# A recurrence in 64 steps with the first half's later layers laid beside it: folding the h operand, Newton columns for the norms, and some 60 small units placed by name

## The chip, the cores and the metric

The kernel runs on the 8 cores of one Trainium2 chip, each core with 4 of the 32 sequences and no traffic between cores. The time is device microseconds of the slowest core. A core has a matmul engine (PE), a vector engine (DVE), a scalar engine (ACT), a general engine (POOL) and a queue engine for transfers (SP). Each runs its own instructions in order and waits on semaphores for the others, so an instruction that waits holds up everything written behind it on its engine.

## The reference

Four pairs of layers on `x` of 32x64x128, each added to `x` after a layer norm without weights (cut to what matters here):

```
x = x + attention0(norm(x), ctx)       # 16 heads of 8
x = x + gelu_ffn(norm(x))              # rank 32, width 512
x = x + recurrence(norm(x), ctx)       # 64 steps, one behind the other
x = x + moe1(norm(x))                  # top 1 of 8, and a shared expert
x = x + mlstm(norm(x), ctx)            # 4 heads, normed by head at its end
x = x + quantised_conv_ffn(norm(x))    # two ternary products, a 3-tap convolution
x = x + sampled_attention(ctx, norm(x))
x = x + moe2(norm(x))                  # top 2 of 8
_layernorm(x): (x - mean) / sqrt(var + eps)

step(h, c, attn):                      # of the recurrence
  gates = concat(x_t, attn) @ W_ih.T + h @ W_hh.T + biases
  i, f, g, o = split(gates)
  c = sigmoid(f) * c + sigmoid(i) * tanh(g);  h = sigmoid(o) * tanh(c)
  alpha = softmax((h @ Wq.T) . context)
  attn = tanh(concat(alpha . context, h) @ Wout.T + b_out)   # also the output
```

## The kernel before

`x` lies as 128 features by 256 tokens (4 sequences of 64). The recurrence is the spine. Everything before it that its first 16 tokens need is done first; the attention and the gelu layer of the other 48 tokens run beside steps 1 to 13; packs for the later layers are prepared beside steps 17 to 23; from step 33 on the later layers of the first 33 tokens (`RANGE_A[0]`) run beside the rest of the steps. After the last step come, interleaved by `side_by_side`, the sampled attention of the first half and the later layers of the second half, and at the end the second sampled attention and the last mixture over all tokens.

What runs beside the steps is written as Python generators, one for each engine, that yield a slot number before each unit of work. A step has three thirds: `meanwhile(3 * t)`, `meanwhile(3 * t + 1)` and `meanwhile(3 * t + 2)` are called at three places among the step's own instructions, and `in_thirds` puts all units there whose slot is due. On PE the thirds are ahead of the scores (L643), ahead of the softmax sum (L656) and behind the context product (L663). On DVE they stand behind `l_hp` (L681), behind the reciprocal `l_rcp` (L684) and behind the last transposition `l_yt` (L689). On ACT they are ahead of the exponential (L697), ahead of the tanh of `attn` (L699) and behind it. Since the engines run in order, a unit that takes longer than the gap it stands in moves the step.

PE also issues products whose result nobody reads: `FILL_BEFORE` of them ahead of the scores and `FILL_AFTER` behind the context product (`l_fill`, L625, 128x384 bf16), each group only where PE has no unit due in that third (`pending`).

The end of a step in the old order is: context product on PE into PSUM, then on DVE `l_y` = product * `l_rcp` + `l_hp` (L688) and its transposition `l_yt` (L689), then on ACT the tanh into `l_attn` (L699), then on PE the four products of `l_attn` with the gates' weights (L631), then ACT's tanh of the gates (L693). `l_hp` is h times the h-half of `Wout`, plus `b_out`, copied out of PSUM.

A norm (`ln_tensor`, `ln_scalar`, `ln_vector`) is: centre on PE, square on ACT, mean on PE over 128 partitions for every column, square root on ACT (L165), reciprocal (L168) and product (L173) on DVE over all columns. Sqrt is in another function table of ACT than tanh and exp, so an ACT_TABLE_LOAD stands ahead of it and another ahead of the next tanh or exp. There are seven norms beside the steps: two in the gelu part (steps 10 and 13), and `norm4`, `norm5`, `heads5`, `norm6`, `norm7` (steps 34, 46, 54, 55, 60). The Ln in `l5_scalar` (L1086) costs two loads as well, and the gelu two.

Of the kernel before, what the change touches and what calls it, by code (L numbers as in the profile page):

```python
# [76 lines left out]
def build(nc, w, mask, out):  # L77
    ctx = ExitStack()
    with ctx:
# [339 lines left out]
        def early_tensor(pe, part):  # L419
# [31 lines left out]
            for which in (1, 2):  # L451
                yield at + 1
                pe.wait_ge(x_done, done(part, which))
                yield from ln_tensor(pe, at + 1, 2 * part + which, x_bt[:, :, t0:t1], B * (t1 - t0))
                if part == 0:
                    a1_project_rest(pe, 3 + 2 * which)
                if which == 1:
                    yield from f2_tensor(pe, at + 3, part)
# [1368 lines left out]
```

## Time and profile before

| what | value |
| --- | --- |
| median of 3 runs | 586.66 us (585.77 to 587.26) |
| the profiled execution's own time | 586.85 us |
| its span on the slowest core (core 3) | 585.3 us; the eight cores 575.0 to 585.3 |
| busy share | PE 72%, PE weight loads 45%, DVE 49%, ACT 31%, POOL 6% |
| `attn` of the first step, of the last step | 51.8 us, 415.1 us |

Every engine's share is an average over parts with different limits. PE's share counts the products that nobody reads. The start of the tanh L699 marks the steps: 63 steps from 51.8 to 415.1 us, 5.77 us each on average, and 170.2 us behind the last.

### The profile page before, as it was taken

How to read it: one execution, taken by the hardware profiler on the slowest of the kernel's cores; microseconds unless marked ns; L12 is line 12 of the kernel's file. 1: busy time of each engine (PE TensorE's matmuls, PEld its weight loads, DVE VectorE, ACT ScalarE, POOL GpSimd, SP SyncE). 2: the span in 40 equal slices, each digit the busy share in tenths (PEclk: the TensorE clock that was granted, in tenths of full speed). 3: DMA queues.
4: the chain of work that ended last, by engine and by line, in shares of the span. 5: the costliest groups of instructions: out<-in, count | busy, mean ns of one | idle time of the engine just before them, and what ended most of it. 6: DMA issues, size and time to landing. Idle time of an engine off the chain costs nothing.

```text
span 585.3 us, 17355 instructions; the slowest of 8 cores (575.0 to 585.3 us)
## 1 busy us (share of the span) xinstructions
PE 420.3 (72%) x7402; PEld 265.9 (45%) x7402; DVE 284.7 (49%) x1112; ACT 182.7 (31%) x596; POOL 35.5 (6%) x61
## 2 busy tenths in 40 slices
PE   3667876687768887678877984777698843464597
PEld 2555443353434443345543542443477722352366
DVE  1325546434455444565553545564545455334644
ACT  2044343443212222422234125323324333143011
POOL 1710006300020000000000000000000000000000
PEclk9977676667968999798995656677769555556889
DMA  8001322223320000000000000000000000000000
GB/s 239 12 2 38 79 88 62 62 63 77 108 64 2 3 2 3 3 2 3 2 2 2 1 3 2 2 1 3 1 0 3 1 1 0 1 2 1 1 1 9
DMA packets 3820, 13.92 MB, mean 24 GB/s; under 512 B 544, under 2 KB 672, under 8 KB 3488
## 3 DMA queue, kind: packets, MB, share of 16 engines
q1 hardware_dynamic: 3744, 12.82, 7.8%
q8 instruction: 59, 0.97, 0.7%
q14 instruction: 17, 0.14, 0.1%
HBM read 12.68 MB, written 0.13 MB: 22 GB/s over the span
## 4 chain that ended last, share of the span: by engine, by line
PE 50%; DVE 26%; ACT 16%; issue 6%; DMA 1%; DVEq 0%; SPq 0%; ACTq 0%
PE ps L625 9%; PE ps L631 4%; ACT l_p L697 4%; PE ps L643 4%; PE ps L804 4%; PE ps L663 3%; PE ps L813 3%; PE ps L791 3%; DVE l_pt L683 3%; ACT L165 3%; DVE l_nmax L680 2%; DVE ln_r L168 2%; PE ps L224 2%; DVE l_uv L674 2%; PE ps L617 2%
## 5 line engine op out<-in xcount | busy, mean ns | idle before, releaser
L625 PE MATMUL ps<-l_fill 128*128 128x384 bf16 x330 | 84.7, 394 | 1.6 <-DVE m_l L927 1.3
L625 PEld LDWEIGHTS ps<-l_fill 128*128 128x128 bf16 x330 | 30.6, 110 | 34.7 <-issue 23.9
L674 DVE SCALAR_TENSOR_TENSOR l_uv<-l_tt 128x64 f32<-128x64 f32 x64 | 16.0, 250 | 56.2 <-ACT l_tt L693 55.8
L699 ACT ACTIVATE l_attn<-l_yt 128x4 f32<-128x4 f32 x64 | 13.2, 205 | 86.2 <-DVE l_yt L689 86.2
L697 ACT ACTIVATE l_p<-ps,l_nmax 128x65 f32<-128x65 f32 x64 | 20.3, 317 | 56.9 <-DVE l_nmax L680 56.8
L643 PE MATMUL ps<-l_cq,l_hm 128*4 128x64 f32 x512 | 21.0, 239 | 23.4 <-DVE l_hm L679 23.2
L656 PE MATMUL ps<-l_sum,pack_lstm 128*4 128x1 f32 x512 | 13.7, 166 | 31.5 <-ACT l_p L697 31.3
L631 PE MATMUL ps<-pack_lstm,l_attn 128*4 128x128 f32 x504 | 31.1, 328 | 6.8 <-ACT l_attn L699 6.5
L617 PE MATMUL ps<-pack_lstm,xn 128*4 128x128 f32 x512 | 33.1, 342 | 0.0
L680 DVE TENSOR_REDUCE l_nmax<-ps 128x1 f32<-128x65 f32 x64 | 14.4, 225 | 36.5 <-PE ps L643 36.5
L168 DVE RECIPROCAL ln_r<-ln_r 128x132 f32<-128x132 f32 (+5 forms) x16 | 16.8, 1052 | 31.1 <-ACT ln_r L165 31.1
L693 ACT ACTIVATE l_tt<-ps 128x96 f32<-128x96 f32 x64 | 16.1, 251 | 49.3 <-PE ps L631 48.4
L656 PEld LDWEIGHTS ps<-l_sum,pack_lstm 128*4 128x4 f32 x512 | 7.2, 85 | 52.7 <-ACT l_p L697 52.6
L663 PE MATMUL ps<-l_cw,l_pt 128*4 128x32 f32 x1024 | 21.1, 206 | 11.3 <-DVE l_pt L683 7.5
L653 PE MATMUL ps<-pack_lstm,l_hm 128*4 128x128 f32 x504 | 28.9, 306 | 0.0
L695 ACT ACTIVATE l_tc<-l_ct 128x4 f32<-128x4 f32 x64 | 13.1, 205 | 50.3 <-DVE l_ct L676 50.3
L791 PE MATMUL ps<-mx_hid,pack_moe 128*128 128x132 f32 (+2 forms) x108 | 23.2, 343 | 4.5 <-DVE mx_hid L855 4.5
L804 PE MATMUL ps<-mx_xn,pack_moe 128*128 128x132 f32 (+2 forms) x108 | 26.1, 373 | 0.0
L683 DVE STREAM_TRANSPOSE l_pt<-l_p 128x64 f32<-128x64 f32 x64 | 15.6, 244 | 21.1 <-ACT l_p L697 20.6
L813 PE MATMUL ps<-mx_xw,pack_moe 128*128 128x132 f32 (+2 forms) x108 | 25.6, 367 | 0.0
L892 ACT ACTIVATE mx_th<-ps 128x264 f32<-128x264 f32 (+2 forms) x27 | 12.1, 450 | 39.8 <-PE ps L804 39.8
L688 DVE SCALAR_TENSOR_TENSOR l_y<-ps,l_rcp,l_hp 128x32 f32<-128x32 f32 x64 | 16.0, 250 | 15.6 <-PE ps L663 15.3
(311 smaller groups left out, 826.7 us busy)
## 6 DMA issues: line engine op xcount, KB each, us to landing
pack_moe<-in_moe SPq DMA_DIRECT2D x16, 433.0 KB, 3.5
pack_lstm<-in_lstm SPq DMA_DIRECT2D x1, 1586.5 KB, 13.7
pack_attn<-in_attn SPq DMA_DIRECT2D x1, 1048.5 KB, 8.6
pack_mid<-in_mid SPq DMA_DIRECT2D x2, 485.5 KB, 3.5
pack_mid<-in_mid SPq DMA_DIRECT2D x2, 485.0 KB, 3.6
pack_first<-in_first SPq DMA_DIRECT2D x1, 448.0 KB, 3.4
pack_ffn<-in_ffn SPq DMA_DIRECT2D x1, 402.5 KB, 9.7
out_x<-pack_first SPq DMA_DIRECT2D x1, 128.0 KB, 1.7
```

Source lines behind the costliest of these rows:

```text
L168: begin(nc.vector.reciprocal(ln_r[:, 0:cols], ln_r[:, 0:cols]).wait_op(ln_std, n + 1, GE))
L617: nc.tensor.matmul(g[32 * j:32 * j + B], xn[:, t:TOK:T], w_x[:, j, :], start=True, stop=False)
L625: nc.tensor.matmul(ps[:, SC, 128:128 + FILL], l_fill16[:, 0:128], l_fill16[:, 0:FILL], start=True, stop=True)
L631: mm = nc.tensor.matmul(g[32 * j:32 * j + B], l_attn[:, t - 1, :], w_a[:, j, :], start=False, stop=True)
L643: mm = nc.tensor.matmul(score[32 * j:32 * j + B, 0:T], l_hm[:, cut(j, B)], l_cq[:, cut(j, T)], start=False, stop=True)
L653: nc.tensor.matmul(g[32 * j:32 * j + B], l_h, w_h[:, j, :], start=False, stop=False)
L663: mm = nc.tensor.matmul(ctxt[t % 2][32 * j:32 * j + B], l_pt[:, 32 * k:32 * k + B], l_cw[:, k, cut(j, 32)], start=k == 0, stop=k == 1)
L683: nc.vector.transpose(l_pt[:, :], l_p[:, 0:T]).wait_op(l_exp_ready, t + 1, GE).then_inc(l_pt_ready, 1)
L697: nc.scalar.activation(l_p[:, :], score, ACT.Exp, bias=l_nmax[:, :], accum_out=l_sum[:, :]).wait_op(l_max_ready, t + 1, GE).then_inc(l_exp ...
L791: mm = nc.tensor.matmul(ps[:, MIX_OUT, 0:cols], weight("down", e, k), mx_hid[i % 2][:, cut(k, cols)], start=i == 0 and k == 0, stop=i == l ...
L804: mm = nc.tensor.matmul(ps[:, GATE_BANK[i % 2], cut(k, cols)], weight("gate", e, k), mx_xn[:, 0:cols], start=True, stop=True)
L813: mm = nc.tensor.matmul(ps[:, up_bank[i % ahead], cut(k, cols)], weight("up", e, k), mx_xw[i % 2][:, 0:cols], start=True, stop=True)
```

## The change

1. **Folded h operand.** `hpart` is now 4 products of 128 columns with a column of h spread over 32 rows, so that every row of a sequence's context table sees the same h part. DVE adds it to the context table (`l_ch` = `l_cw` + hpart, 128x256, in place of `l_hp`, 128x32; `b_out` is in `l_cw` from the start). The softmax sums to one, so the context product over `l_ch`, times `l_rcp`, is the whole argument of the tanh. ACT takes that tanh straight from PSUM with `scale=l_rcp`, and DVE's transposition writes `l_attn` (now 32 wide). `l_y` on DVE is gone, and the order is PE, ACT, DVE, PE.
2. **Norms of the steps.** `lnc_*` puts the tokens on partitions: the sum of squares is a product with one column, so the variance is 66x2 numbers (66x8 for the heads). DVE adds eps, POOL makes the inverse root by an integer guess and two Newton rounds (9 dependent instructions), PE spreads it back over 128 partitions, ACT copies, DVE multiplies. No Sqrt and no reciprocal over 132 columns. POOL also takes the Ln of the mlstm as a series of 17 dependent instructions (`l5_log_gpsimd`). In the layers behind the recurrence the old form stays.
3. **Small units.** `units_beside` names each piece of the later layers and its third; the mixture has a body of its own for it (`ms_*`). Work that stood in one third of each step now stands in all three, and reaches further: the last pieces have slots 192 to 196, where the steps end at 191, so they run right behind the last step, ahead of everything else.
4. `FILL_AFTER` is 3 in place of 5. DVE's first third stands now between `l_hm` and `l_nmax`, ahead of the maximum.

```
-            nc.vector.tensor_tensor(l_hp[:, :], hpart[t % 2], v["b_out"], ALU.add)...
-            meanwhile(3 * t)
+            nc.vector.tensor_tensor(l_ch[:, :, :], l_cw[:, :, :], spread(hpart[t % 2], 1, 2), ALU.add)...
...
-            nc.vector.scalar_tensor_tensor(l_y[:, :], ctxt[t % 2], l_rcp[:, :], l_hp[:, :], ALU.mult, ALU.add)...
-            nc.vector.transpose(l_yt[:, :], l_y[:, :])...
+            nc.vector.transpose(l_attn[:, t, :], l_y[:, :])...
...
-            nc.scalar.activation(l_attn[:, t, :], l_yt[:, 0:B], ACT.Tanh)...
+            act.wait_ge(l_rcp_ready, t + 1)
+            nc.scalar.activation(l_y[:, :], ctxt[t % 2], ACT.Tanh, scale=l_rcp[:, :])...
...
-        L_TOTAL, FILL, FILL_BEFORE, FILL_AFTER = 72, 384, 4, 5
+        L_TOTAL, FILL, FILL_BEFORE, FILL_AFTER = 72, 384, 4, 3
...
+            pstep(pool, nc.gpsimd.tensor_scalar(y.bitcast(I32), var.bitcast(I32), -0.5, GUESS, ALU.mult, ALU.add))
+            for k, (inner, outer) in enumerate(NEWTON):
+                pstep(pool, nc.gpsimd.tensor_tensor(t, y, var, ALU.mult))
+                pstep(pool, nc.gpsimd.tensor_tensor(t, t, y, ALU.mult))
+                pstep(pool, nc.gpsimd.tensor_scalar(t, t, inner, outer, ALU.mult, ALU.add))
+                ins = nc.gpsimd.tensor_tensor(y, t, y, ALU.mult)
...
+            norm = (2, (0,)), (1, (1,))
+            put("norm4", *norm)
+            items = [(third, ((name, i),)) for i in range(1, len(ITEMS)) for third, name in ((0, "gate"), (1, "product"), (2, "up"))]
+            put("mix4", (2, ("first",)), (0, ("best",)), (1, ("hot",)), (2, ("up0",)), *items, (0, ("last",)), (1, ("add",)))
```

DVE in a quiet step of the old kernel, with nothing beside it (names as in the text above):

```order
L680 TENSOR_REDUCE l_nmax<-ps 128x1
L681 TENSOR_TENSOR l_hp<-ps,pack_lstm 128x32
L683 STREAM_TRANSPOSE l_pt<-l_p 128x64
L684 RECIPROCAL l_rcp<-ps 128x1
L688 SCALAR_TENSOR_TENSOR l_y<-ps,l_rcp,l_hp 128x32
L689 STREAM_TRANSPOSE l_yt<-l_y 128x32
```

The same place in the changed kernel:

```order
L748 TENSOR_REDUCE l_nmax<-ps 128x1
L749 TENSOR_TENSOR l_ch<-l_cw,ps 128x256
L750 STREAM_TRANSPOSE l_pt<-l_p 128x64
L751 RECIPROCAL l_rcp<-ps 128x1
L753 STREAM_TRANSPOSE l_attn<-l_y 128x32
```

One instruction behind the context product has gone from DVE, and the one between maximum and transposition has grown from 32 to 256 columns.

PE in a step of the mixture in the old kernel (L804 gate, L785 weight spread, L813 up, L791 down), from the scores to the next gates:

```order
L643 MATMUL ps<-l_cq,l_hm 4x64 x4
L648 MATMUL ps<-pack_lstm,l_hm 4x32 x4
L653 MATMUL ps<-pack_lstm,l_hm 4x128 x4
L656 MATMUL ps<-l_sum,pack_lstm 4x1 x4
L663 MATMUL ps<-l_cw,l_pt 4x32 x8
L804 MATMUL ps<-mx_xn,pack_moe 128x132 x2
L785 MATMUL ps<-mx_wrow,mx_pick 128x132
L813 MATMUL ps<-mx_xw,pack_moe 128x132 x2
L791 MATMUL ps<-mx_hid,pack_moe 128x132 x2
L631 MATMUL ps<-pack_lstm,l_attn 4x128 x4
```

And in the changed kernel (L982 gate, L999 spread, L989 up, L1002 down; L698 is the gates' product):

```order
L707 MATMUL ps<-l_colmask,l_rowmask 32x65 x4
L982 MATMUL ps<-mx_xn,pack_moe 128x132 x2
L1002 MATMUL ps<-mx_hid,pack_moe 128x132
L710 MATMUL ps<-l_cq,l_hm 4x64 x4
L715 MATMUL ps<-pack_lstm,l_hm 32x128 x4
L720 MATMUL ps<-pack_lstm,l_hm 4x128 x4
L1002 MATMUL ps<-mx_hid,pack_moe 128x132
L723 MATMUL ps<-l_sum,pack_lstm 4x1 x4
L730 MATMUL ps<-l_ch,l_pt 4x32 x8
L989 MATMUL ps<-mx_xw,pack_moe 128x132 x2
L999 MATMUL ps<-mx_wrow,mx_pick 128x132
L698 MATMUL ps<-pack_lstm,l_attn 4x128 x4
```

Seven products in a row ahead of the next gates have become three, one and three, and the four fills that stood ahead of the scores in these steps are not issued any more, since a unit is due in that third.

PE where the mlstm's running sum is made (L1231 takes POOL's `l_logf`, L1219 are scores), in the changed kernel:

```order
L707 MATMUL ps<-l_colmask,l_rowmask 32x65 x4
L1231 MATMUL ps<-l_logf,pack_mid 128x8
L1219 MATMUL ps<-l_xn,l_k 128x66
L710 MATMUL ps<-l_cq,l_hm 4x64 x4
L715 MATMUL ps<-pack_lstm,l_hm 32x128 x4
```

It stood behind the context product of a step, and stands now in the first third of step 47, ahead of that step's scores.

## Rows read from the trace of the kernel before

**Rows 1.** The page's chain of work that ended last, shares of the span.

```profile
PE 50%; DVE 26%; ACT 16%; issue 6%; DMA 1%; DVEq 0%; SPq 0%; ACTq 0%
```

**Rows 2.** Windows (from:to us, length, busy us of each engine, PE clock): parts, quiet steps.

```profile
51.80:138.30 86.50, 64.32 (x1168) 36.16 (x1169) 43.49 (x173) 34.76 (x123) 17.19 (x24) 0.68 0.26 71
138.30:231.50 93.20, 72.60 (x1557) 36.98 (x1555) 45.68 (x229) 21.97 (x115) 3.38 (x4) 0.91 0.13 36
190.80:231.50 40.70, 32.04 (x731) 16.32 (x729) 18.78 (x99) 10.45 (x55) 0.00 (x0) 1.00 0.01 3
231.50:415.10 183.60, 139.96 (x2583) 82.00 (x2582) 96.19 (x428) 61.76 (x236) 0.00 (x0) 0.78 0.01 2
415.10:585.30 170.20, 112.04 (x1139) 85.58 (x1137) 83.14 (x232) 49.13 (x94) 0.00 (x0) 0.67 0.01 2
```

**Rows 3.** Timeline of a quiet step (start, length, instruction, idle before).

```profile
217.28 0.97 PE L625 MATMUL ps<-l_fill 128*128 128x384 bf16 x5
217.34 0.25 DVE L688 SCALAR_TENSOR_TENSOR l_y<-ps,l_rcp,l_hp 128x32 f32<-128x32 f32 x1 [0.21 <-PE ps L663]
...
217.87 0.21 ACT L699 ACTIVATE l_attn<-l_yt 128x4 f32<-128x4 f32 x1 [1.24 <-DVE l_yt L689]
218.18 0.40 PE L631 MATMUL ps<-pack_lstm,l_attn 128*4 128x128 f32 x8
...
220.62 0.18 DVE L681 TENSOR_TENSOR l_hp<-ps,pack_lstm 128x32 f32<-128x32 f32 x1
...
221.18 0.25 DVE L683 STREAM_TRANSPOSE l_pt<-l_p 128x64 f32<-128x64 f32 x1 [0.37 <-ACT l_p L697]
```

**Rows 4.** Groups by line and form on ACT, 52 to 400 us (count | busy, mean ns).

```profile
L697 ACT ACTIVATE l_p<-ps,l_nmax 128x65 f32<-128x65 f32 x60 | 19.0, 317 | 52.7 <-DVE l_nmax L680 52.7
L694 ACT ACTIVATE l_tt<-ps 128x32 f32<-128x32 f32 x60 | 11.6, 193 | 0.0
```

**Rows 5.** Groups by line and form on DVE, 236 to 400 us.

```profile
L1061 DVE TENSOR_TENSOR l_e<-ps,l_g 128x264 f32<-128x264 f32 x2 | 0.9, 432 | 1.9 <-PE ps L1024 1.9
```

**Rows 6.** Timeline of a step whose clock was low.

```profile
404.45 1.78 PE L625 MATMUL ps<-l_fill 128*128 128x384 bf16 x5
...
406.16 0.61 PE L631 MATMUL ps<-pack_lstm,l_attn 128*4 128x128 f32 x8
```

**Rows 7.** Windows of the seven steps with a norm: their sum.

```profile
sum 52.00, PE 28.87 PEld 16.15 DVE 26.90 ACT 29.67 POOL 0.00; mean PE 4.12 PEld 2.31 DVE 3.84 ACT 4.24 POOL 0.00
```

**Rows 8.** Timeline of the norm in step 46.

```profile
305.63 1.28 ACT L165 ACT_TABLE_LOAD   x1
...
308.55 0.24 DVE L688 SCALAR_TENSOR_TENSOR l_y<-ps,l_rcp,l_hp 128x32 f32<-128x32 f32 x1
```

**Rows 9.** Timeline of POOL: four starts, each waiting for the one before.

```profile
20.92 0.53 POOL L566 TENSOR_SCALAR b_th<-b_th 128x128 f32<-128x128 f32 x1 [0.16 <-POOL b_th L564]
21.64 0.61 POOL L570 CAST l_part<-b_th 128x512 bf16<-128x512 f32 x1 [0.19 <-POOL b_th L566]
...
23.12 0.09 POOL L572 MEMSET l_ones<- 1x4 bf16 x1
23.35 0.61 POOL L575 CAST b_hq<-l_part 128x512 f32<-128x512 bf16 x1
```

**Rows 10.** Timeline of PE and ACT at the end of a mixture step.

```profile
286.14 0.21 ACT L699 ACTIVATE l_attn<-l_yt 128x4 f32<-128x4 f32 x1 [1.24 <-DVE l_yt L689]
...
287.39 0.40 PE L631 MATMUL ps<-pack_lstm,l_attn 128*4 128x128 f32 x8
```

**Rows 11.** Windows: mixture, mlstm and ffn steps, and the three last steps.

```profile
243.40:302.10 58.70, 48.94 (x954) 31.19 (x954) 34.11 (x155) 15.34 (x75) 0.00 (x0) 0.94 0.01 2
309.10:352.10 43.00, 37.48 (x608) 21.28 (x607) 18.97 (x90) 11.94 (x50) 0.00 (x0) 0.57 0.01 2
367.50:391.90 24.40, 17.63 (x322) 10.08 (x323) 15.22 (x66) 8.22 (x36) 0.00 (x0) 0.71 0.01 2
400.10:415.10 15.00, 12.36 (x221) 5.63 (x222) 6.26 (x33) 3.48 (x19) 0.00 (x0) 0.75 0.01 2
```

More of the change, by code:

```diff
@@ new lines, in lnc_scalar, with lnc_vector @@
+        def lnc_scalar(act, u, n, cols):
+            yield u[0]
+            nc.scalar.activation(ln_q[:, 0:cols], ps[:, LNB, 0:cols], ACT.Square).wait_op(ln_centred, n + 1, GE).then_inc(ln_squared, 1)
+            yield u[1]
+            nc.scalar.copy(ln_r[:, 0:cols], ps[:, LNB, 256:256 + cols]).wait_op(lnc_spread, lnc_index(n) + 1, GE).then_inc(lnc_copied, 1)
+        def lnc_vector(dve, u, n, cols, dst, eps, groups=1):
+            size = cols // 2
+            yield u[0]
+            if n > 3:
+                dve.wait_ge(ln_std, n)
+            nc.vector.tensor_scalar(lnc_v[0:size, 0:2 * groups], ps[0:size, LNB, 256:256 + 2 * groups], eps, None, ALU.add).wait_op(ln_var, n + 1, GE).then_inc(lnc_var, 1)
+            yield u[1]
+            c, r = ps[:, LNB, 0:cols], ln_r[:, 0:cols]
+            if len(dst.shape) == 3:
+                c, r = [a.rearrange("p (a b) -> p a b", a=dst.shape[1]) for a in (c, r)]
+            nc.vector.tensor_tensor(dst, c, r, ALU.mult).wait_op(lnc_copied, lnc_index(n) + 1, GE).then_inc(ln_done, 1)
@@ L995, in l5_tensor, with scores @@
             heads = iter([(i, h) for i in range(PAIRS) for h in range(NH)])
-            def scores(n):
-                for i, h in (next(heads) for _ in range(n)):
+            def scores(stage):
+                for i, h in (next(heads) for _ in range(SCORES[c][stage])):
                     q = l5_xn_bt[:, 2 * i:2 * i + 2, a0:a1]
@@ L1016, in l5_tensor @@
             mm.then_inc(l5_rows, 1)
[L1017 to L1019 removed]
+            scores(5)
             nm_bt = l5_nm[:, :].rearrange("p (b t) -> p b t", b=B)
@@ new lines, in units_alone, with put @@
+        def units_alone():
+            u, first = {}, 1
+            def put(stage, count, *groups):
+                nonlocal first
+                u[stage] = {name: first + n for n, names in enumerate(groups) for name in names}
+                u[stage]["at"] = first
+                first += count
+            put("norm4", 2)
+            put("mix4", len(ITEMS) + 3)
+            put("norm5", 2)
+            put("lstm5", 8, ("gates",), ("abs", "series", "more"), ("run",), ("rows", "scan", "fm", "minus"), [("pick", n) for n in range(4)] + [("bias", 0), ("causal", 0)],
+                [("pick", n) for n in range(4, 9)] + [("bias", 1), ("causal", 1), ("exp", 0), "en", ("c", 0)], [("exp", 1), ("c", 1), ("sums", 0)], [("sums", 1), "absn", "n", "inverse", "h"])
+            put("heads5", 2)
+            put("norm6", 2)
+            put("ffn6", 9, ["first"] + [("x", k) for k in ("max", "scale", ("round", 0), ("worth", 0), ("round", 1), ("worth", 1))], ("turn",),
+                [("up", k) for k in range(FB)] + [("copy", k) for k in range(FB)], [("mid", k) for k in range(FB)] + [("conv", k) for k in range(4)], [("conv", k) for k in range(4, 8)],
+                ("tanh", "silu"), [("h", k) for k in range(FB)] + [("hidden", k) for k in ("max", "scale", ("round", 0), ("worth", 0))], [("hq", k) for k in range(FB)] + ["hqt"],
+                [("out", k) for k in range(FB)] + ["add"])
+            put("norm7", 2)
+            return u
@@ L1532, in later_scalar, with norm @@
-            yield from ln_scalar(act, AT["norm7"], ln_index(c, 4), NB, eps_ln)
+            u = UNITS[c]
+            def norm(stage, which, cols, eps):
+                if c == 0:
+                    return lnc_scalar(act, u[stage], ln_index(c, which), cols)
+                return ln_scalar(act, u[stage]["at"], ln_index(c, which), cols, eps)
+            yield from norm("norm4", 0, na, eps_ln)
+            if c == 0:
+                yield from ms_scalar(act, u["mix4"])
+            else:
+                yield from mx_scalar(act, u["mix4"]["at"], c, False)
@@ L1556, in build @@
+            yield from mx_scalar(act, ROUTE8, 1, True)
         PREPARE = 34
```

536 lines of the change are left out of this document (391 added, 145 removed).

## The prediction

> **What bounds the kernel now.** I read the chain of waits first. PE holds half of it, and ACT and DVE most of the rest [rows 1]: no engine is full, the work is handed round. So I looked for the loop, and cut the span at the starts of the tanh L699. 63 steps lie between 51.8 and 415.1 us, and 170.2 us of other work behind them [rows 2]. In a stretch with nothing beside them nine steps take 40.7 us, 4.52 each, at the full 2.4 GHz [rows 2]. That is the floor of the old loop: 63 x 4.52 = 284.8 us. The three windows of the loop add up to 363.3, so 78.5 us are what the work beside the steps costs.
>
> The timeline of a quiet step shows the loop itself. From the context product's end, `l_y` starts at 217.34, ACT's tanh at 217.87, and the gates' product at 218.18: 0.84 us [rows 3]. The fills of that step take 0.97 us from 217.28, so they end just as PE is wanted [rows 3]. At 1.2 GHz they take 1.78, and PE is late: the gates' product starts 1.71 behind the fills in place of 0.90 [rows 3, 6].
>
> **The change, part by part.** The sum is of changes to the loop's 363.3 us.
>
> *Shorter chain.* Of the 0.84 us the new order keeps a tanh on ACT, a transposition on DVE (0.25 for 64 columns [rows 3], 0.21 for these 32) and three handoffs of 0.04 to 0.10. The tanh reads 32 columns of PSUM with a column as its scale. L694 reads the same shape with a constant scale in 0.193; L697, with a column as bias, takes 0.317 for 65 columns [rows 4]. I take 0.29: like L694, plus some 0.10 of what L697 pays beyond its width. 0.29 + 0.21 + 0.12 = 0.62, so 0.22 less a step, 63 x 0.22 = **-13.9**. With L694's own 0.19 it is 0.32 a step (-20), with 0.317 and the handoffs at their longest 0.14 (-9). The Trainium skill (ScalarE: Activation LUTs, What ACT_TABLE_LOAD costs) charges about 93 ns for each operand that is a column. By it the tanh costs 0.29 and the rule speaks against a gain of 0.32; the sum would be the same -14.
>
> *The wider add.* `l_ch` is 256 columns. The nearest row is a 264-column add from PSUM at 0.432 [rows 5]. It starts where `l_hp` stood, 220.7, and ends near 221.13; the transposition waits for the exponential until 221.18 [rows 3]. The exponential hides it: 0 at full clock. Without that cover it would cost 0.25, and at half clock, where PE makes the h part later, up to 0.13.
>
> *Fills 5 to 3.* At full clock 3 fills take 0.58, and the shorter chain wants PE at 0.68: no cost. At half clock they take 1.07 where five took 1.78, and some 0.6 us comes back in each quiet step that runs there. Ahead of step 33 I count five: **-3**.
>
> *Norms.* Seven steps hold a norm, together 52.0 us [rows 7], 52.0 - 7 x 4.52 = 20.4 over the floor. Two table loads of 1.28 and a reciprocal over all columns stand there ahead of the tanh: in step 46 the first load starts at 305.63 and `l_y` only at 308.55 [rows 8], 2.9 us behind it. All that goes. New is POOL's chain of 9 dependent instructions. The trace has no such chain; the nearest bounds are start to start 0.23 us for a memset (23.12 to 23.35) and 0.72 for 128x128 (20.92 to 21.64) [rows 9]. The operands are 66x2, nearer to the small one but with arithmetic, so 0.34: 3.0 us. The norm is opened in the last third of a step, where PE waits for ACT's square (+0.2), and closed in the second third of the next, some 3.0 us after POOL can start plus the spreading product and the copy, which I put at +0.7. So +0.9 in the four norms 4, 5, heads and 6. The two early ones have a whole step between their halves: +0.4 each. Norm 7 lies behind the last step with nothing to hide it: the last two of four output products, add, centre, square, mean, eps, POOL's 3.0, spread, copy, product come to about 6.5 us, and on all engines the tail is queued behind it. Other work in these steps stays at 3.5. So 0.8 + 3.6 + 3.5 + 6.5 = 14.4 for 20.4: **-6.0**.
>
> *Mixture.* 243.4 to 302.1 is 11 steps in 58.7 us [rows 11], 9.0 over the floor. Seven products stand there ahead of the gates' product, which starts 1.25 us behind the start of `attn`'s tanh instead of 0.31 [rows 10, 3]. Split one, three and three (the pieces in the change's order), at full clock each third has about the room: three products of 0.22 in the 1.0 us the fills leave, one in 0.38, two and a spread in 0.6. I leave 0.2 a step, 2.2 in all: **-6.8**.
>
> *mlstm.* Seven steps, 43.0 us [rows 11], 11.4 over. The two loads of Ln and the 8-product units go; small units leave 5.0. But POOL's series is 17 dependent instructions, 17 x 0.34 = 5.8 us, and has only the stretch from the second third of step 46 to the first of step 47, about 1.9 us, before PE needs it ahead of its scores. Everything of that step is queued behind PE there: +3.9. 8.9 for 11.4: **-2.5**.
>
> *Ffn.* Four steps and the three last, 24.4 + 15.0 [rows 11], 7.7 over. Spread over eight steps, with three activations on ACT in one third and a 512-column maximum in another, I leave 5.6: **-2.1**.
>
> *Early steps.* DVE's first third now runs beside PE's scores and not beside the exponential; in steps 1 and 6, where that third holds the attention's shift, half a microsecond each comes back: **-1**.
>
> *Elsewhere* nothing: the start, the 170.2 us behind the steps [rows 2] and the second half's layers have the same instructions in the same order.
>
> Sum: 13.9 + 3 + 6.0 + 6.8 + 2.5 + 2.1 + 1 = 35.3 us. The profiled execution took 586.85, which is 0.2 above the median of the runs, with 585.3 of span. 586.85 - 35.3 = 551.5 us, a span of 550.
>
> **The rivals.**
>
> *Forecast, 540 to 562: 0.52.*
>
> *More than that, about 537: 0.18.* The tanh at 0.20 (-6), POOL at 0.23 a link (-6), units that fit wholly (-3). For it speaks that the norms' price is made of one unknown.
>
> *The clock falls: 0.12.* Quiet steps keep 2.4 GHz with nine fills, and PE busy 32.04 of 40.7 us [rows 2]. Afterwards they have seven; in the mixture the four fills ahead of the scores are gone. If PE falls to 1.2 GHz there, a step is longer by about 0.5 (products 0.40 to 0.61 [rows 3, 6], fills late by 0.3): 27 quiet and mixture steps, +13, so 565. Against it: the shorter step leaves PE's share nearly where it was, 3.3 of 4.3.
>
> *DVE and POOL take turns: 0.05.* DVE's own chain of a step has three operations with two inputs from SBUF, and POOL's links now fall among them. If one waits for the other whenever they meet, each of 8 chains is longer by two or three DVE operations of 0.25, +6 us, 558. The Trainium skill (SBUF — State Buffer, SBUF: two separate sides) has GpSimd locked out by exactly such VectorE operations. No row here has small POOL operations beside them.
>
> *POOL is dear: 0.07 for 565 to 585, and 0.06 for slower.* The place is PE's wait for POOL in steps 34, 45, 54, 55, in step 47, and behind the last step. From 0.34 on, each 0.1 us a link costs 9 x 5 + 17 = 62 links, and 18 more in the early norms from about 0.45: 6 to 8 us. With the upper bound of 0.72 it is +27, 579. At about 0.80 a link the gain is gone; a handoff that costs more than the trace's 0.16 idle on top of a 0.6 us operation would do it. That is the case on the other side.
>
> **How the numbers follow.** A difference of 0.3%, 1.8 us, is about what a measurement of this kernel tells from none. The likeliest case gives 551.5. For 8 in 10 the low end takes in the middle of the larger gain, 535, and the high end the lower clock and the beginning of a dear POOL, 572. Faster: all cases but the last, 0.93; within 0.3% 0.01; slower 0.06.
>
> **What would show it.** Quiet steps of 4.3 us (4.2 to 4.4). In the last step's tail, about 6 us from the last transposition to the first sampled product. POOL's links start to start 0.34, `l_ch` ending before the exponential. One step near 8 us at step 47, with PE waiting for POOL ahead of L1231. Norm steps near 5.2 in place of 7.0 to 8.4. Only two table loads left beside the steps, at the gelu. The span behind the last step 176 us. The prediction would be wrong first by POOL's links, and next by a clock that drops where the fills went.

## The result, and the profile after

The changed kernel takes 558.13 us (median of 4 runs, 556.99 to 558.84), the one before 586.29 (585.77 to 587.26) beside it: a ratio of 0.9513, 95% interval 0.9496 to 0.9529, or 28.2 us less. The prediction was 551.5 with a range of 535 to 572. The time is in the range; the gain is 7 us smaller than the sum had it, and that it is not further off is in part luck, since two misses of about 6 us each offset one another (see below).

The profiled execution took 558.15 us, its span on the slowest core (core 7) 556.6. Its chain of waits, answering to [rows 1], has a POOL share now:

```profile
PE 49%; DVE 26%; ACT 14%; issue 7%; DMA 2%; POOL 1%; POOLq 0%; SPq 0%; DVEq 0%; ACTq 0%
```

Windows of the changed kernel (columns as in [rows 2]): the first steps as far as the end of step 14, on to step 33, quiet steps alone, the rest of the steps, and all behind the last. They are cut at starts of the new tanh L764; only 143.00 lies 1.2 us behind one.

```profile
51.15:143.00 91.85, 71.67 (x1295) 42.52 (x1286) 44.83 (x171) 32.58 (x125) 19.75 (x41) 0.70 0.26 72
143.00:227.67 84.67, 66.01 (x1520) 35.18 (x1509) 47.09 (x210) 23.41 (x114) 4.43 (x6) 0.98 0.12 34
185.00:223.40 38.40, 31.16 (x712) 16.01 (x713) 19.35 (x90) 11.23 (x55) 0.00 (x0) 1.00 0.01 2
227.67:378.23 150.56, 124.52 (x2483) 77.49 (x2484) 87.23 (x385) 46.82 (x214) 10.56 (x53) 0.84 0.01 3
378.23:556.60 178.37, 115.65 (x1153) 88.57 (x1153) 84.05 (x236) 50.01 (x96) 1.68 (x9) 0.66 0.01 2
```

The loop is 327.1 us in place of 363.3. The part behind it is 178.4 in place of 170.2 [rows 2]. Nine quiet steps take 38.40, 4.27 each in place of 4.52.

The same cut for all eight cores, as means, by stretches of steps (a step begins at ACT's tanh of the gates; two such means for the same code differ by up to 1 us in steps 0 to 8, 1.4 in steps 9 to 14, about 1 in the start, in steps 44 to 47 and behind the last step, and 0.6 elsewhere; the clock falls at other moments on each core):

| stretch | before | after | difference |
| --- | --- | --- | --- |
| steps 0 to 14 | 96.1 | 92.3 | -3.8 |
| 15 to 32 | 87.3 | 82.3 | -5.0 |
| 33, 34 (norm 4) | 12.9 | 11.0 | -1.9 |
| 35 to 43 (mixture) | 48.3 | 40.0 | -8.3 |
| 44 to 47 (norm 5, series) | 25.8 | 28.0 | +2.2 |
| 48 to 55 | 48.5 | 41.3 | -7.2 |
| 56 to 62 | 42.6 | 31.7 | -10.9 |
| behind the last | 172.6 | 178.8 | +6.3 |
| the start | 47.3 | 48.1 | +0.8 |

A quiet step of the changed kernel (timeline), beside [rows 3]:

```profile
206.27 0.65 PE L692 MATMUL ps<-l_fill 128*128 128x384 bf16 x3
206.33 0.29 ACT L764 ACTIVATE l_y<-ps,l_rcp 128x32 f32<-128x32 f32 x1 [0.71 <-PE ps L730]
206.65 0.21 DVE L753 STREAM_TRANSPOSE l_attn<-l_y 128x32 f32<-128x32 f32 x1 [0.53 <-ACT l_y L764]
206.92 0.40 PE L698 MATMUL ps<-pack_lstm,l_attn 128*4 128x128 f32 x8
...
209.44 0.42 DVE L749 TENSOR_TENSOR l_ch<-l_cw,ps 128x256 f32<-128x256 f32 x1
...
209.92 0.24 DVE L750 STREAM_TRANSPOSE l_pt<-l_p 128x64 f32<-128x64 f32 x1
```

From the tanh's start to the gates' product it is 0.59 where it was 0.84 from `l_y`'s start. `l_ch` ends at 209.86, before `l_pt` can start.

Groups on ACT by line and form, 52 to 370 us, answering to [rows 4]:

```profile
L761 ACT ACTIVATE l_p<-ps,l_nmax 128x65 f32<-128x65 f32 x61 | 19.4, 318 | 63.2 <-DVE l_nmax L748 63.0
L764 ACT ACTIVATE l_y<-ps,l_rcp 128x32 f32<-128x32 f32 x61 | 17.7, 289 | 43.9 <-PE ps L730 41.2 <-DVE l_rcp L751 2.7
L758 ACT ACTIVATE l_tt<-ps 128x32 f32<-128x32 f32 x61 | 11.8, 193 | 0.0
```

The tanh with a column as its scale takes 0.289, 0.096 more than L758 of the same shape: the 0.29 of the sum. The Trainium skill (ScalarE: Activation LUTs, What ACT_TABLE_LOAD costs) charges about 93 ns for such an operand. The trace agrees, with 96.

POOL's links in the norm of steps 44 and 45:

```profile
280.79 0.19 POOL L221 TENSOR_SCALAR lnc_y<-lnc_v 66x2 int32<-66x2 int32 x1 [48.69 <-DVE lnc_v L210]
281.12 0.19 POOL L223 TENSOR_TENSOR lnc_t<-lnc_y,lnc_v 66x2 f32<-66x2 f32 x1
...
283.50 0.19 POOL L226 TENSOR_TENSOR lnc_y<-lnc_t,lnc_y 66x2 f32<-66x2 f32 x1
```

Each starts 0.34 us behind the one before (0.19 of work, 0.15 of handoff), nine in 2.9 us. The POOL price was estimated rightly.

The series, on POOL and on PE:

```profile
...
296.31 0.21 POOL L1201 TENSOR_TENSOR l_logf<-l_z,l_acc 128x8 f32<-128x8 f32 x1
...
296.57 0.59 PE L1231 MATMUL ps<-l_logf,pack_mid 128*128 128x8 f32 x2 [4.73 <-POOL l_logf L1201]
```

PE stands still for 4.73 us ahead of L1231, and step 47 takes 10.9 us on this core (10.2 as the mean of the cores). Behind the wait the clock is 1.2 GHz for 7 us, as it was already when the wait began (0.50 from 291 us on):

```profile
296.57:303.80 7.23, 7.08 (x83) 3.48 (x83) 3.18 (x14) 1.25 (x6) 0.00 (x0) 0.50 0.01 3
```

The end of a mixture step, answering to [rows 10]: the two products of `up` and the weight spread are behind the context product, and the gates' product starts 0.66 behind the tanh in place of 1.25.

```profile
257.04 0.72 PE L989 MATMUL ps<-mx_xw,pack_moe 128*128 128x132 f32 x4
257.18 0.29 ACT L764 ACTIVATE l_y<-ps,l_rcp 128x32 f32<-128x32 f32 x1 [0.71 <-PE ps L730]
257.69 0.23 PE L999 MATMUL ps<-mx_wrow,mx_pick 8*128 8x132 bf16 x1
257.84 0.40 PE L698 MATMUL ps<-pack_lstm,l_attn 128*4 128x128 f32 x8
```

Behind the last step, norm 7 by itself, at 1.2 GHz from 379 us on:

```profile
378.14 1.33 PE L1436 MATMUL ps<-b_hqt,pack_mid 128*128 128x128 f32 x8
...
378.55 0.21 DVE L753 STREAM_TRANSPOSE l_attn<-l_y 128x32 f32<-128x32 f32 x1 [0.53 <-ACT l_y L764]
379.95 0.77 PE L185 MATMUL ps<-pack_first 128*128 128x128 f32 x2 [0.48 <-DVE pack_first L1459]
382.09 0.18 POOL L221 TENSOR_SCALAR lnc_y<-lnc_v 64x2 int32<-64x2 int32 x1 [40.93 <-DVE lnc_v L210]
385.11 1.08 PE L196 MATMUL ps<-pack_first,lnc_y 64*128 64x64 f32 x4 [3.37 <-POOL lnc_y L226]
386.88 0.80 PE L1559 MATMUL ps<-d_xn,pack_mid 128*128 128x128 f32 x2 [0.68 <-DVE d_xn L215]
```

From the last transposition's end to the first sampled product 8.1 us pass, not 6.

### The profile page after: what moved, and what is told of

Same layout as the page of the kernel before. It is cut to its first block, busy times and chain, and to the rows that moved or that the text cites. A ratio compares the mean times of both kernels' runs of the same rounds, so it can differ in the third digit from the quotient of the medians.

```text
span 556.6 us, 17337 instructions; the slowest of 8 cores (551.1 to 556.6 us)
## 1 busy us (share of the span) xinstructions
PE 408.9 (73%) x7374; PEld 268.6 (48%) x7374; DVE 279.5 (50%) x1050; ACT 167.9 (30%) x579; POOL 51.5 (9%) x141
## 4 chain that ended last, share of the span: by engine, by line
PE 49%; DVE 26%; ACT 14%; issue 7%; DMA 2%; POOL 1%; POOLq 0%; SPq 0%; DVEq 0%; ACTq 0%
PE ps L692 5%; PE ps L698 4%; ACT l_p L761 4%; PE ps L710 3%; PE ps L730 3%; PE ps L878 3%; PE ps L869 3%; PE ps L856 2%; DVE l_uv L741 2%; DVE l_tt L742 2%; DVE l_pt L750 2%; DVE l_nmax L748 2%; ACT l_tt L757 2%; DVE l_ct L743 2%; ACT l_tc L759 2%
## 5 line engine op out<-in xcount | busy, mean ns | idle before, releaser
L692 PE MATMUL ps<-l_fill 128*128 128x384 bf16 x248 | 62.0, 376 | 1.8 <-DVE m_l L1127 1.3
L741 DVE SCALAR_TENSOR_TENSOR l_uv<-l_tt 128x64 f32<-128x64 f32 x64 | 16.4, 256 | 46.2 <-ACT l_tt L757 45.9
L692 PEld LDWEIGHTS ps<-l_fill 128*128 128x128 bf16 x248 | 21.2, 105 | 23.7 <-issue 14.5
L764 ACT ACTIVATE l_y<-ps,l_rcp 128x32 f32<-128x32 f32 x64 | 18.5, 290 | 45.6 <-PE ps L730 42.8
L723 PE MATMUL ps<-l_sum,pack_lstm 128*4 128x1 f32 x512 | 13.9, 166 | 23.6 <-ACT l_p L761 23.5
L698 PE MATMUL ps<-pack_lstm,l_attn 128*4 128x128 f32 x504 | 29.5, 312 | 1.3 <-DVE l_attn L753 1.0
L715 PE MATMUL ps<-pack_lstm,l_hm 128*32 128x128 f32 x512 | 29.9, 310 | 0.0
L720 PE MATMUL ps<-pack_lstm,l_hm 128*4 128x128 f32 x504 | 28.8, 304 | 0.0
L749 DVE TENSOR_TENSOR l_ch<-l_cw,ps 128x256 f32<-128x256 f32 x64 | 26.9, 421 | 2.8 <-PE ps L715 2.6
L748 DVE TENSOR_REDUCE l_nmax<-ps 128x1 f32<-128x65 f32 x64 | 14.4, 225 | 26.1 <-PE ps L710 25.5
L753 DVE STREAM_TRANSPOSE l_attn<-l_y 128x32 f32<-128x32 f32 x64 | 13.5, 211 | 24.8 <-ACT l_y L764 24.5
L730 PE MATMUL ps<-l_ch,l_pt 128*4 128x32 f32 x1024 | 20.2, 200 | 4.1
L710 PEld LDWEIGHTS ps<-l_cq,l_hm 128*4 128x4 f32 x512 | 7.3, 84 | 30.6 <-DVE l_hm L746 28.9
L957 ACT ACTIVATE mx_th<-ps 128x248 f32<-128x248 f32 (+1 forms) x18 | 8.8, 488 | 39.1 <-PE ps L869 39.1
L856 PE MATMUL ps<-mx_hid,pack_moe 128*128 128x124 f32 (+1 forms) x72 | 17.0, 364 | 4.5 <-DVE mx_hid L920 4.5
```

What stands on the lines that cost most here:

```text
L692: nc.tensor.matmul(ps[:, SC, 128:128 + FILL], l_fill16[:, 0:128], l_fill16[:, 0:FILL], start=True, stop=True)
L698: mm = nc.tensor.matmul(g[32 * j:32 * j + B], l_attn[:, t - 1, 0:B], w_a[:, j, :], start=False, stop=True)
L710: mm = nc.tensor.matmul(score[32 * j:32 * j + B, 0:T], l_hm[:, cut(j, B)], l_cq[:, cut(j, T)], start=False, stop=True)
L715: mm = nc.tensor.matmul(hpart[t % 2][32 * b:32 * b + 32], l_h[:, b:b + 1].broadcast_to([128, 32]), v["wout_h"], start=True, stop=True)
L720: nc.tensor.matmul(g[32 * j:32 * j + B], l_h, w_h[:, j, :], start=False, stop=False)
L730: mm = nc.tensor.matmul(ctxt[t % 2][32 * j:32 * j + B], l_pt[:, 32 * k:32 * k + B], l_ch[:, k, cut(j, 32)], start=k == 0, stop=k == 1)
```

## The experiments

The largest single shortfall lies in steps 0 to 14, and is as large as what is missing in the whole. There the sum wanted some 11 less (15 x 0.22 for the chain, up to 3 for the fills, about 2 for each of two norms, 1 for DVE's third) and got 3.8. All times below are medians; a ratio is to the kernel before, which ran beside them at 586.0 to 586.9.

**1. The chain and the fills alone.** The kernel before, with the folded h operand and

```
-        L_TOTAL, FILL, FILL_BEFORE, FILL_AFTER = 72, 384, 4, 5
+        L_TOTAL, FILL, FILL_BEFORE, FILL_AFTER = 72, 384, 4, 3
```

Expected:

> The kernel before with the folded h operand and FILL_AFTER 3 alone; norms, units and the place of DVE's first third as before. The prediction's terms (chain -13.9, fills -3): 586.3 - 16.9 = 569.4 us, quiet steps 4.27 in place of 4.52, and steps 1 to 14 shorter by 0.22 each. Rival: at half clock, where PE and not the chain of ACT and DVE ends last, the shorter chain gives nothing in steps 1 to 14 and beside the norms: some 25 steps less, about -9, 577.

Measured 576.23, ratio 0.9822 (0.9804 to 0.9839): -10.4 us, not -16.9. The total is near the rival's, which did not name the mixture. By stretches: steps 0 to 14 -0.9, 15 to 32 -2.9, 33 to 62 -5.4. A mixture step, 5.43 long at full clock in the kernel before too, is not shortened at all, as this timeline of its end shows:

```profile
280.33 0.29 ACT L697 ACTIVATE l_y<-ps,l_rcp 128x32 f32<-128x32 f32 x1 [0.71 <-PE ps L663]
...
282.08 0.40 PE L631 MATMUL ps<-pack_lstm,l_attn 128*4 128x128 f32 x8
```

The transposition follows the tanh, so `l_attn` is there by 280.9; PE is at the mixture's products until 282.1. A shorter chain is worth its 0.25 only where the chain ends last. Steps 22 and 23, which have a unit on DVE in the first third, are not shortened either (4.51 for 4.52 and 4.61); experiments 5 and 11 say why.

**2. The two early norms in the old form.**

```
-                    yield from lnc_tensor(pe, (at + 1, at + 4), 2 + which, ...)
+                yield from ln_tensor(pe, at + 1, 2 * part + which, ...)
```

> The changed kernel with the two early norms (of the gelu layer and of the recurrence's input) in the old form, Sqrt and reciprocal over all columns, and their units in the old slots. The prediction (new form saves 2 x 2.3 us there): 558.1 + 4.6 = 562.7. Rival, from the comparison (steps 9 to 14 only 0.6 us shorter): the new form opens ahead of the scores, at half clock, and costs PE and DVE as much as it saves: 557 to 559, steps 9 to 14 within 1 us of 37.7.

Measured 558.14, ratio 0.9517 (0.9486 to 0.9547): no difference in time. In the profile steps 0 to 14 are 94.3 long against 92.3 (91.3 to 92.7 in the kernels with the same early code), so the new form gives about 2 us there, at most 3; its two norms were to give 4.6. The edit changes a second thing, though. POOL runs in order, and its preparations for the later layers stand behind its part of the early norms. Without that part they run beside step 8 again and not beside steps 13 and 14. As means of the cores, old form against new: step 8 takes 9.1 against 6.9, steps 9 to 12 with the two norms 28.8 against 25.5, steps 13 and 14 together 8.5 against 12.3. So the norms themselves give some 3 us, and about half of that goes again with the moved preparations; what these do to DVE is in the last section. The two effects were not measured apart. The timeline of the changed kernel's first early norm says what the new form costs:

```profile
104.42 0.98 PE L185 MATMUL ps<-pack_first 128*128 128x192 f32 x2 [0.20 <-DVE pack_first L394]
105.44 0.33 ACT L201 ACTIVATE ln_q<-ps 128x192 f32<-128x192 f32 x1 [0.31 <-PE ps L185]
105.91 0.77 PE L188 MATMUL ps<-pack_first,ln_q 128*96 128x1 f32 x4 [0.51 <-ACT ln_q L201]
106.61 0.39 PE L710 MATMUL ps<-l_cq,l_hm 128*4 128x64 f32 x8
...
110.77 1.17 PE L196 MATMUL ps<-pack_first,lnc_y 96*128 96x96 f32 x4
```

It is opened in the first third, ahead of the scores, and on this core at 1.2 GHz: `l_hm` was ready at 105.33 and the scores start at 106.61. The spreading product is another 1.17 ahead of scores.

**3. The logarithm on ACT.**

```
-            if c == 1:
-                nc.scalar.activation(fa, fa, ACT.Ln, bias=1.0)...
+            nc.scalar.activation(fa, fa, ACT.Ln, bias=1.0)...
...
-            l5_log_gpsimd(pool)
```

> The changed kernel with the logarithm of the mlstm's first half as ACT's Ln again and without POOL's series, slots unchanged. If POOL's 17 links hold PE (4.7 us idle ahead of L1231), step 47 goes from 10.9 to about 5.5, and two table loads come back in step 46, of which some 1.5 us are exposed: 558.1 - 5.4 + 1.5 = 554. Rival: the step is long for another reason (the clock falls behind the wait anyway, or the loads cost what the series cost): 558 to 560.

Measured 553.79, ratio 0.9441 (0.9427 to 0.9455): 4.2 us faster than the changed kernel by the ratios. Steps 46 and 47 together take 12.3 in place of 15.7. The two table loads that the series removes cost less than the series.

**4. One more Newton round.**

```
+            ROUNDS_OF = NEWTON + (NEWTON[1],) * 1
-            for k, (inner, outer) in enumerate(NEWTON):
+            for k, (inner, outer) in enumerate(ROUNDS_OF):
```

> The changed kernel with one more Newton round in each of its seven norms (4 links, 1.35 us, more on POOL each; the norms get more exact). By the prediction POOL's links are on the path in norms 4, 5, heads, 6 and 7 and hidden in the two early ones: 5 x 1.35 = +6.8, 564.9. Rival: the norm's closing half has slack beside the steps, as steps 33, 53 and 54 of 5.0 to 5.7 us suggest, and only norm 7 behind the last step pays: +1.4 to +3, 560 to 561.

Measured 567.15, ratio 0.968 (0.9657 to 0.9704): +9.8 by the ratios, for 28 links of 0.34, 9.5 us. Nearly all are on the path: steps 33 and 34 +1.2, 44 and 45 +1.7, 53 to 55 with two norms +3.1, behind the last step +1.7, and in steps 9 to 14, where the two early norms' 2.7 were held to be hidden, at least 1.5 (39.2, where the unchanged code gives 36.3 to 37.7). Neither theory had that last part.

**5. DVE's first third back behind `l_ch`.**

```
-            meanwhile(3 * t)
             nc.vector.tensor_reduce(l_nmax[:, :], score, ...)
             nc.vector.tensor_tensor(l_ch[:, :, :], ...)
+            meanwhile(3 * t)
```

> The changed kernel with DVE's first third behind l_ch again. The prediction: DVE's place gains 1 us, in steps 1 and 6 where the third holds the attention's shift: 559.1, steps 1 and 6 longer by about 0.5 each. Rival: the place matters more, since small units of the later layers (the causal minimum, the scan's sum, the 512-column maximum) now stand in that third and would hold l_pt: 561 to 563. Second rival: nothing, 558.

Measured 568.69, ratio 0.9697 (0.964 to 0.9754): +10.8, interval 7 to 14, more than either rival. Most stretches with DVE work in that third lose: 0 to 14 +2.1, 15 to 32 +3.0, mixture +1.3, 44 to 47 +1.4, 56 to 62 +2.5; steps 48 to 55 lose nothing. Two timelines of DVE in step 22, first with the third back behind `l_ch`:

```profile
185.98 0.42 DVE L748 TENSOR_TENSOR l_ch<-l_cw,ps 128x256 f32<-128x256 f32 x1
186.32 0.48 DVE L1375 TENSOR_SCALAR pack_mid<-pack_mid,b_wscale 128x512 f32<-128x512 f32 x1
186.72 0.23 DVE L750 STREAM_TRANSPOSE l_pt<-l_p 128x64 f32<-128x64 f32 x1
```

and the changed kernel:

```profile
178.85 0.48 DVE L1375 TENSOR_SCALAR pack_mid<-pack_mid,b_wscale 128x512 f32<-128x512 f32 x1
179.35 0.23 DVE L748 TENSOR_REDUCE l_nmax<-ps 128x1 f32<-128x65 f32 x1
179.57 0.42 DVE L749 TENSOR_TENSOR l_ch<-l_cw,ps 128x256 f32<-128x256 f32 x1
180.05 0.24 DVE L750 STREAM_TRANSPOSE l_pt<-l_p 128x64 f32<-128x64 f32 x1
```

Behind `l_ch` the 512-column unit ends after the exponential, and `l_pt` starts 0.74 after `l_ch`'s start in place of 0.48: that step is 4.51 long, not 4.27. The cover under the exponential holds `l_ch` or a unit, not both. Ahead of the maximum the unit lies beside PE's scores.

**6. Five fills.** `FILL_AFTER` 5 in the changed kernel.

> The changed kernel with FILL_AFTER 5. The chain behind the context product is now about 0.65 us and five fills take 0.97 at full clock, so PE should be late by 0.25 to 0.3 in each step that has fills there: quiet steps from 4.27 back to 4.5, about 25 steps of 63, +6, and +1 to +2 at half clock: 565. Rival: the fills buy clock, the share of full clock rises and pays a part of it: 560 to 562.

Measured 560.99, ratio 0.9556 (0.9522 to 0.959): +2.5. Quiet steps are 4.52, and steps 15 to 32 are 3.0 longer, as the first theory had it, which put the whole at +7. Timeline of a quiet step:

```profile
208.78 0.97 PE L692 MATMUL ps<-l_fill 128*128 128x384 bf16 x5
...
209.68 0.40 PE L698 MATMUL ps<-pack_lstm,l_attn 128*4 128x128 f32 x8
```

So the shorter chain needs fewer fills: with five, nothing of it is left in a quiet step. Outside steps 15 to 32 five fills cost nothing that can be told. The total lies in the rival's range (560 to 562), but its reason, that the fills buy clock which pays a part, is not shown: the other stretches differ from those of the changed code by no more than the same code does from itself, or are longer.

**7. The series moved.**

```
-            (2, ("gates",)), (0, ("abs",)), (1, ("series",)), (2, ("more",)), (0, ("run",)), (1, ("rows",)), (2, ("scan",)), (0, ("fm",)), (1, ("minus",)),
+            (2, ("gates",)), (0, ("abs", "series")), (1, ()), (2, ("more",)), (0, ()), (1, ("run",)), (2, ("rows",)), (0, ("scan",)), (1, ("fm", "minus")),
```

> The changed kernel with the series begun a third of a step earlier (DVE's three operations in the first third of step 46) and its result wanted a third later (run in the second third of step 47, scan in the first of step 48, fm and minus together; all else in its slot). PE's wait of 4.7 us ahead of L1231 should shrink by the 1.3 to 1.7 us of the earlier start and the 1.3 of the later use: step 47 about 8, total 555.3. Rival: the wait only moves to the softmax sum and DVE is held in step 46 by ACT: 557 to 558.

Measured 553.59, ratio 0.9431 (0.9391 to 0.9471): 4.8 faster than the changed kernel by the ratios. Step 47 takes 5.2 in place of 10.9 (5.3 for 10.2 as means of the cores), and the wait is nearly gone (timeline, series and PE):

```profile
...
295.00 0.21 POOL L1201 TENSOR_TENSOR l_logf<-l_z,l_acc 128x8 f32<-128x8 f32 x1
295.26 0.39 PE L1231 MATMUL ps<-l_logf,pack_mid 128*128 128x8 f32 x2
```

I had taken off only the two slots' own distance. A third further on PE has the whole of the step's own exchange between scores and exponential behind it. The clock is 0.50 in step 46 on at least seven cores of either kernel; here it comes back within step 47 (0.74 to 0.82 over the step, against 0.50 to 0.55), and steps 48 and 49 are 1.0 longer together.

**8. The ffn in fewer thirds.** Its units from `up` on without empty thirds (slots 172 to 190 in place of 173 to 193).

> The changed kernel with the ffn's units without empty thirds (slots 172 to 190 in place of 173 to 193), so that norm 7 opens in the last third of the last step and only its closing half lies behind. The prediction puts 6.5 us behind the last step, of which the two last output products, the add and the opening are about 2.5: behind the last gates' tanh 176.3 in place of 178.8, total 555.6 to 556.5. Rival: the denser units lengthen the steps 57 to 63 by as much: 558.

Measured 554.36, ratio 0.9447 (0.942 to 0.9474): 3.9 faster by the ratios, more than the 2 expected. The part behind the last step is 176.6 in place of 178.8, and steps 56 to 62 are as long as before (31.8 against 31.7). The other 1.7 us lie outside the steps that the edit touches, and the interval allows for them.

**9. Both.**

> The changed kernel with both changes of slots, the series begun earlier and used later, and the ffn without empty thirds. They touch different steps; if the two gains add, 558.1 - 4.5 - 3.8 = 549.8. Rival: a half of one goes, since the wait at step 47 only gave the clock back earlier: 551.5.

Measured 551.08, ratio 0.9402 (0.9374 to 0.9429): 549.8 was the sum of the two gains, 551.5 the rival's. It lies at the rival's end; the interval holds both.

**10. One step less.** Besides, `n` and `inverse` in one third and `h` in the third in which the heads' norm is opened.

```
-                ... (0, ("absn",)), (1, ("n",)), (2, ("inverse",)), (0, ("h",)))
+                ... (0, ("absn",)), (1, ("n", "inverse")), (2, ("h",)))
+            last -= 1
```

> As the kernel with series and ffn moved, and the mlstm's end one step earlier: n and inverse in one third, h and the opening of the heads' norm in the next, so all that follows stands a step earlier and norm 7 is closed inside the last step but one. If POOL's nine links, spreading, copy and product of norm 7 (about 4.5 us) are what is left behind the last step, and the 264-column reciprocal ahead of the last transposition costs about 1: 549.8 - 4.5 + 1.3 = 546.6. Rival: behind the last step other work waits for the same thing and nothing more comes back: 550.

Measured 548.54, ratio 0.9372 (0.9343 to 0.9401): the lowest median of this study, 36.8 us under the one before and 8.3 under the changed one by the ratios, but only 1.8 under experiment 9, whose interval it overlaps. Behind the last step it is 172.0 where experiment 9 has 177.5, and step 52 pays 3.2 of it on this core, not 1.3: behind DVE's 0.98 us for the reciprocal come the norm's opening and two waits of PE ahead of the gates' product. A timeline of its last step's end:

```profile
379.30 0.62 PE L196 MATMUL ps<-pack_first,lnc_y 64*128 64x64 f32 x4 [1.08 <-POOL lnc_y L226]
...
380.71 0.21 DVE L753 STREAM_TRANSPOSE l_attn<-l_y 128x32 f32<-128x32 f32 x1 [0.17 <-ACT l_y L764]
380.93 0.38 PE L1559 MATMUL ps<-d_xn,pack_mid 128*128 128x128 f32 x2
```

The first sampled product waits for the step and no longer for the norm.

**11. Chain, fills and the place of DVE's third, in the kernel before.**

> The kernel before with the folded h operand, FILL_AFTER 3 and DVE's first third ahead of the maximum; norms and units as before. Putting the third back in the changed kernel cost 10.6 us. If the place by itself is worth that, this one takes 576.2 - 10 = 566. Rival: the place pays where the first third holds DVE work, which in the old units is only steps 1 to 23 and the norms: steps 15 to 32 shorter by 2, steps 0 to 14 by 2, the later layers by nothing: 572.

Measured 568.87, ratio 0.9707 (0.9673 to 0.9742): 6.7 under experiment 1 by the ratios, between the first theory's 10 and the rival's 4. The place gives 1.9 in steps 15 to 32 and 2.4 in 0 to 14, and nothing in the old mixture. Steps 22 and 23 are 4.27 now: a part of what the place gives is the chain's own 0.25, which `l_ch` had taken back wherever a unit stood behind it.

**12. POOL's preparations in pieces.** On experiment 10's kernel, `l_k` in 8 instructions back to back, `mx_pick` in 16 of which each waits for the one before.

```
-                pstep(pool, nc.gpsimd.tensor_tensor(pick3[:, :, :], pick3[:, :, :], ...
+                for e in range(E):
+                    mine = pick3[:, e:e + 1, :]
+                    pstep(pool, nc.gpsimd.tensor_tensor(mine, mine, ...
```

> The kernel with series, ffn and the mlstm's end moved (548.5), and two preparations on POOL cut into pieces: l_k (L1169) into 8 back to back, mx_pick (L798) into 16, each waiting for the one before. In the changed kernel DVE's two-input operations from SBUF take 1.40 and 1.77 us in place of 0.2 while these two run, in steps 13 and 14. If DVE is held for one POOL instruction at a time, both steps fall by 1.2 to 1.5: 546. If the hold lasts over instructions back to back and only a gap ends it, step 14 alone falls by 1.3: 547.2. Rival: DVE is late for another reason, and nothing changes: 548.5.

Measured 550.5, ratio 0.9393 (0.9366 to 0.9419): no gain. The mechanism shows all the same, as the second theory had it. In step 13, beside the instructions back to back, DVE is still held; in step 14, beside those with gaps, it is not, and the step falls from 6.3 to 4.9 (mean of the cores). Timeline of POOL and DVE's L741:

```profile
127.06 2.91 POOL L1172 TENSOR_TENSOR l_k<-pack_first,pack_mid 128x128 f32<-128x128 f32 x8
128.78 1.51 DVE L741 SCALAR_TENSOR_TENSOR l_uv<-l_tt 128x64 f32<-128x64 f32 x1
...
135.27 0.40 DVE L741 SCALAR_TENSOR_TENSOR l_uv<-l_tt 128x64 f32<-128x64 f32 x1 [1.27 <-ACT l_tt L757]
```

Where the 1.4 us went again is open: step 13 is 0.9 longer in this profile (6.7 for 5.9), and the pieces take POOL longer in all.

## Why the prediction was right, and where it missed

The three kernels in a row split the whole gain: chain and fills -10.4, DVE's place -6.7, norms, units and series -11.4, by their ratios -28.5 together. The sum had -16.9, -1 and -17.4. Within the last part norms, units and series were not taken apart as wholes; below they are read from stretches of steps.

**Shorter chain (-13.9): the step that was mis-sized.** Its 0.25 a quiet step and its 0.29 tanh were right (0.22 was the estimate). But it was counted 63 times, and by itself, fills included, it gave 10.4 in place of 16.9. In steps 0 to 14 next to nothing came back by itself, and 2.4 more once DVE's third was moved (experiment 11); in the old mixture PE's own products end the step. There the gain came only together with the small units (5.43 without them, 4.34 with them), so it cannot be added to their gain.

**Fills (-3).** The argument that three fit and five don't is shown by experiment 6: at full clock five take the whole gain of the chain. At 1.2 GHz, where the 3 us were to come from, their removal gave nothing that shows.

**Wider add (0) and DVE's place (-1).** `l_ch` is hidden as said, 0.42 ending before `l_pt` starts. But that zero held only because the third was moved away from behind it. The prediction looked at steps 1 and 6; the place is worth 7 to 11 us over the kernel. This is the largest term that was under-sized, and its 5.7 us made up for most of the 6.5 that chain and fills lacked. That the total came out near is owed to this, which is luck.

**Norms (-6.0).** Links of 0.34 and nine in 2.9 us: right. Early ones at +0.4: too good. They were to give 4 to 5 together; the steps that hold them are some 3 shorter. They open ahead of the scores, and POOL's chain is on their path too (experiment 4). What the sum put at nothing without a reason is that POOL's preparations move behind these norms, from step 8 to steps 13 and 14, and hold DVE there (experiment 2). The opening was put at +0.2 beside ACT's square: in step 33 PE starts the gates' product 1.11 behind the tanh's start (227.67 to 228.78) where a quiet step has 0.59, so 0.5. Steps 33 and 34 together are 11.0, 2.5 over two quiet ones, and 44 and 45 are 12.3, 3.8 over, where 0.9 for the norm and 0.5 for other work had been left; in step 45 the granted clock was 0.50 on three cores and about 0.8 on the others. So the norms beside the steps cost more than the sum had. Norm 7 behind the last step: 6.5 was the estimate and +6.3 is measured (mean of the cores), but from parts that were off on both sides, since at half clock that stretch is 8.1 long and not 6.

**Mixture (-6.8).** 4.34 a step where 4.5 was left, 8.3 less over nine steps. Right, with part of the chain's gain in it.

**mlstm (-2.5).** The place and the kind of the wait were right: PE for POOL ahead of L1231. Its size was 4.7, not 3.9, and step 47 runs at 1.2 GHz, which makes it 10.9 and not 8. That clock is not due to the wait: without the series (experiment 3) it is 0.50 to 0.59 in step 47 too, and the step takes 5.8. Steps 44 to 47 got longer by 2.2 in all; steps 47 to 53 fell by 1.7, where this term and the chain had 4.0.

**Ffn (-2.1).** Steps 56 to 62 fell by 10.9. Some 2.5 of it is norm 7, which stood in step 60 and is behind the last step now, and by experiment 5 another 2.5 is DVE's place; the rest is the units, which lie in steps of 4.3 to 5.0. Too little was expected.

**The rivals.** The larger gain (537) did not come. The clock did not fall where that rival had it: quiet steps 1.00, mixture steps 4.34. It was low around the norms, in steps 45 to 47 and behind the last step. POOL was not dear by the link. DVE and POOL do take turns, but not over the links: see the last section.

## What to carry to other kernels

A saving in the chain of a loop is to be multiplied by the iterations in which that chain ends last, and where a second edit changes which those are, both are one term. An operation hidden under a wait is free only once: whatever else stood under it has to be asked for again, and in this kernel moving that was worth 7 to 11 us, beside 10 for chain and fills. A chain handed to an idle engine at 0.34 us a link costs nearly every link where the main engine waits for it in order; starting it one third earlier and reading it one third later, with the four small units behind it moved along, was worth 4.8 us. And an engine that runs in order delays whatever stands behind new work on it, here POOL's preparations.

## What the hardware showed

**DVE is held by POOL while POOL combines two operands.** In steps 13 and 14 of the changed kernel POOL runs preparations that stood beside step 8 before. POOL, then DVE in the same stretch (timelines of the changed kernel):

```profile
130.38 2.05 POOL L1169 TENSOR_TENSOR l_k<-pack_first,pack_mid 128x512 f32<-128x512 f32 x2
...
134.99 4.00 POOL L798 TENSOR_TENSOR mx_pick<-mx_pick,pack_first 24x1024 bf16<-24x1024 bf16 x2
```

```profile
131.33 1.40 DVE L741 SCALAR_TENSOR_TENSOR l_uv<-l_tt 128x64 f32<-128x64 f32 x1
...
137.27 1.77 DVE L742 SCALAR_TENSOR_TENSOR l_tt<-l_uv 128x32 f32<-128x32 f32 x1
```

L741 takes 0.22 and L742 0.19 in a quiet step. Both have two inputs from SBUF, and both end 0.05 to 0.3 us behind the moment when POOL's pair of instructions has ended (132.43, 138.99). The Trainium skill (SBUF — State Buffer, SBUF: two separate sides) has this as an exclusive lock on a shared port pair, held "for the whole instruction". The trace agrees that there is a hold, and goes further: in experiment 12 eight instructions of 0.36 back to back held DVE for 1.5 us, over several of them, while 0.15 us gaps between instructions let it in (0.40). POOL's small links of the norms lengthened DVE's operations by nothing that shows. The old kernel had the same hold: its operations on DVE in step 8 took 2.3 us longer in all, those of steps 13 and 14 here 3.0 longer, so this moved a cost more than it added one.

**The clock was low before PE's long waits began.** At the series the granted clock was 0.59 from 290 to 291 us, with PE busy all of that time, and 0.50 from 291 on, when the wait had not begun; it stayed there until 7 us behind the wait. On the other seven cores it was 0.50 through step 46 already. Behind the last step it fell at about 379 us, inside the products of L1436, and the spreading product took 1.08 there. So in these two places PE's wait for POOL did not bring the low clock about; whether they drew it out is not shown. The four fills ahead of the scores took 1.46 in step 34, behind a norm's opening, and 0.82 in a quiet step.
